# First layer of a four-layer graph network aggregated inside the stage that builds its count matrices

### What does this kernel compute?

```python
agg = segment_sum(x[src], dst, 3125)
x = layernorm(x + relu((x + agg) @ new_w.T + lin_b))            # layer 0; new_w comes from a small GRU
x = layernorm(x + relu(segment_sum(where(type2 == 0, x[src] @ Wd.T + bd, x[src] @ Wc.T + bc), dst) + x @ Ws.T + bs))
for _ in range(2):                                              # layer 2, then a layer norm
    x2 = 0.5 * x2 + 0.5 * segment_sum(x2[src] * edge_sim, dst) / deg   # edge_sim: cosine of edge_attr and a question
x = layernorm(x + gru_cell(segment_sum(x[src] @ Wm.T + bm + embed[type9], dst), x))
```

### What was edited?

The pass of layer 0 goes away. In its place `first_layer(b)` on PE multiplies each block, as it stands evicted in SBUF (`st_c`), with the features: 25 x 3 matmuls of 125 columns and three with the identity that add x itself. It runs at the head of iteration `b + 3`, before `route`, and waits until all of the block is evicted. ACT copies the result of each block to `hT`. The features are split once, early in the building stage (ACT and DVE at `i` 0 and 1). To make room the edge-feature buffers become two instead of three, the similarity block is staged and stored in fifths through seven slots, and a block is evicted in ten sets (three and two columns of the block in turn) instead of nine. The second part of the edge list is loaded by SP instead of ACT, behind the first two edge-feature loads and x. After the building stage x is loaded again into `xb`, and all five linear parts of layer 0 come before the pass of layer 1, which starts with the layer norms' results. The transposes of `counts` and `xb` move to the second group of that pass; the one of the input x is dropped.

```diff
-        L0, L1A, L1B, L2A, L2B, L3 = range(6)
-        PASSES = [(COUNT, xs3[0]), (COUNT, xs3[1]), (CTRL, xs3[1]), (SIM, xa), (SIM, xb), (COUNT, xs3[0])]
+        L1A, L1B, L2A, L2B, L3 = range(5)
+        PASSES = [(COUNT, xs3[1]), (CTRL, xs3[1]), (SIM, xa), (SIM, xb), (COUNT, xs3[0])]
         FIRST, LAST = -4, NC + 2
...
             for i in range(FIRST, LAST):
                 n = i + 4
                 if n < NC:
-                    if n >= 3:
-                        sp.wait_ge(S["dots_done"], 2 * (n - 2))
+                    if n >= 2:
+                        sp.wait_ge(S["dots_done"], 2 * (n - 1))
                     for lo, hi in ((0, 112), (112, B)):
-                        sp.dma_start(attr_buf[n % 3][lo:hi, 0:JS[n], :], attr_dram(n)[lo:hi]).then_inc(attr_in[n % 3], 16)
-                if n == 8:
+                        sp.dma_start(attr_buf[n % 2][lo:hi, 0:JS[n], :], attr_dram(n)[lo:hi]).then_inc(attr_in[n % 2], 16)
+                if n == 1:
                     sp.dma_start(xa[0:B, :, :], x.rearrange("(b p) d -> p b d", p=B)).then_inc(S["ld_x"], 16)
+                    for k, a in enumerate((dst, src, ty2, ty9)):
+                        for c, w in PARTS[1]:
+                            sp.dma_start(ei[:, k, AT[c]:AT[c + w]].rearrange("p (c j) -> p c j", j=JS[c]), edge_dram(a, c, w)).then_inc(S["ld_edges2"], 16)
                 b = i - 3
                 if b == NB - 1:
                     sp.wait_ge(S["dots_done"], 2 * NC)
                     for k in range(2):
-                        sp.wait_ge(row_out[k], 48 * 3)
-                    for k in range(EARLY):
-                        load(0, 0, k)
+                        sp.wait_ge(row_out[k], 32 * 3)
+                    for k in range(SLOTS_S):
+                        sp.wait_ge(sim_out[k], 16 * (FIVES * NB // SLOTS_S - 1))
                 if 0 <= b < NB:
-                    sp.wait_ge(S["set_out"], 2 * SETS * (b + 1))
+                    for k in range(FIVES):
+                        sp.wait_ge(S["set_out"], 2 * (SETS * b + 2 * k + 2))
+                        u = b * FIVES + k
+                        sp.dma_start(dense_b[SIM][b][:, k * GW:(k + 1) * GW], st_s[u % SLOTS_S][:, :, :].rearrange("p s n -> p (s n)"))\
+                            .then_inc(sim_out[u % SLOTS_S], 16)
                     for m in range(2):
                         sp.dma_start(dense_b[m][b], st_c[b % 2][:, m, :, :].rearrange("p s n -> p (s n)")).then_inc(row_out[b % 2], 16)
-                    sp.dma_start(dense_b[SIM][b], st_s[b % 2][:, :, :].rearrange("p s n -> p (s n)")).then_inc(row_out[b % 2], 16)
+            for k in range(SLOTS_S):
+                sp.wait_ge(sim_out[k], 16 * len(range(k, NB * FIVES, SLOTS_S)))
             for k in range(2):
-                sp.wait_ge(row_out[k], 48 * len(range(k, NB, 2)))
+                sp.wait_ge(row_out[k], 32 * len(range(k, NB, 2)))
             sp.sem_inc(S["built"], 1)
+            sp.wait_ge(S["l0_done"], NB)
+            sp.dma_start(xb[0:B, :, :], x.rearrange("(b p) d -> p b d", p=B)).then_inc(S["ld_x0"], 16)
+            for k in range(EARLY):
+                load(0, 0, k)
             sp.wait_ge(S["dots_done"], 2 * NC)
             sp.wait_ge(S["nov_ready"], 1)
             over_n = sp.value_load(nov_i[0:1, 0:1], min_val=0, max_val=E)
...
             act.dma_start(q_bc[:, :], quest.partition_broadcast(B).rearrange("p a d -> p (a d)")).then_inc(S["ld_q"], 16)
-            for o, i in small[0:4]:
-                act.dma_start(o, i).then_inc(S["ld_w"], 16)
-            for n, a in enumerate((dst, src, ty2, ty9)):
-                for c, k in PARTS[1]:
-                    act.dma_start(ei[:, n, AT[c]:AT[c + k]].rearrange("p (c j) -> p c j", j=JS[c]), edge_dram(a, c, k)).then_inc(S["ld_edges2"], 16)
-            for o, i in small[4:]:
+            for o, i in small:
                 act.dma_start(o, i).then_inc(S["ld_w"], 16)
             act.wait_ge(S["w_small"], 1)
...
                     last.then_inc(S["square_done"], 1)
 
             def evict(b, sets):
                 if sets[0] == 0 and b >= 2:
-                    act.wait_ge(row_out[b % 2], 48 * (b // 2))
+                    act.wait_ge(row_out[b % 2], 32 * (b // 2))
+                    act.wait_ge(S["l0_done"], b - 1)
                 for k in sets:
-                    lo, hi = 3 * k, min(NB, 3 * k + 3)
-                    turn = b * SETS + k
-                    ps = bank_sets[turn % 2]
-                    act.wait_ge(S["set_done"], turn + 1)
+                    u, part = b * FIVES + k // 2, slice(3 * (k % 2), 3 + 2 * (k % 2))
+                    lo, hi = GB * (k // 2) + part.start, GB * (k // 2) + part.stop
+                    if k % 2 == 0 and u >= SLOTS_S:
+                        act.wait_ge(sim_out[u % SLOTS_S], 16 * (u // SLOTS_S))
+                    ps = bank_sets[k % 2]
+                    act.wait_ge(S["set_done"], b * SETS + k + 1)
                     nc.scalar.copy(st_c[b % 2][:, :, lo:hi, :],
                                    ps[:, 0:hi - lo, B:3 * B].rearrange("p c (m n) -> p m c n", n=B)).then_inc(S["set_out"], 1)
-                    nc.scalar.copy(st_s[b % 2][:, lo:hi, :], ps[:, 0:hi - lo, 0:B]).then_inc(S["set_out"], 1)
+                    nc.scalar.copy(st_s[u % SLOTS_S][:, part, :], ps[:, 0:hi - lo, 0:B]).then_inc(S["set_out"], 1)
 
             for i in range(FIRST, LAST):
                 if 0 <= i - 3 < NB:
-                    evict(i - 3, range(4, SETS))
+                    evict(i - 3, range(5, SETS))
                 n = i + 1
                 if 0 <= n < NC:
                     act.wait_ge(S["norm_in"], n + 1)
@@ -464,6 +491,9 @@
                     if b >= 2:
                         act.wait_ge(S["hot_full"], 2 * (b - 1))
                         act.wait_ge(S["feat_done"], b - 1)
+                    if b >= 2:
+                        act.wait_ge(S["l0_done"], b - 1)
+                        nc.scalar.copy(hT[:, (b - 2) * B:(b - 1) * B], acc0).then_inc(S["h_out"], 1)
                     for h, batch in enumerate(batches(b)):
                         nc.scalar.copy(fields(b, h), slots[:, 0:6, b % 2, batch.start:batch.stop].unsqueeze(3).to_broadcast([128, 6, len(batch), 4]))
                     nc.scalar.copy(ftab[:, b % 2, :, 0], slots[:, CTL, b % 2, :])
@@ -476,7 +506,7 @@
...
@@ -487,11 +517,17 @@
                         nc.scalar.activation(gru[:, k:k + 1], gi_ps[:, k:k + 1], ACT.Sigmoid, bias=gru[:, 6 + k:7 + k]).then_inc(S["gru_rz"], 1)
                     act.wait_ge(S["gru_t"], 1)
                     nc.scalar.activation(gru[:, 4:5], gru[:, 3:4], ACT.Tanh).then_inc(S["gru_n"], 1)
-                k = i + 1
+                k = i
                 if 0 <= k < 16:
-                    if k >= 2:
-                        act.wait_ge(S["wt_used"], k - 1)
-                    act.dma_start(wtr[:, k % 2, :], wt[:, k * 1024:(k + 1) * 1024]).then_inc(S[f"wt_in{k % 2}"], 16)
+                    if k >= 1:
+                        act.wait_ge(S["wt_used"], k)
+                    act.dma_start(wtr, wt[:, k * 1024:(k + 1) * 1024]).then_inc(S["wt_in"], 16)
+                if i == 0:
+                    act.wait_ge(S["ld_x"], 16)
+                    nc.scalar.copy(xs_a[:, 0, :, :], xa[0:B, :, :]).then_inc(S["xs_hi"], 1)
+                if i == 1:
+                    act.wait_ge(S["xs_rest"], 1)
+                    nc.scalar.copy(xs_a[:, 1, :, :], x_t).then_inc(S["xs_mid"], 1)
                 n = i + 1
                 if 0 <= n < NC:
                     w = JS[n]
...
                     nc.scalar.copy(fq[:, n % 2, 0:ALL, 0:w, :], sim3[:, n % 2, :, 0:w].unsqueeze(3).to_broadcast([B, 3, w, 4]))\
                         .then_inc(S["fq_done"], 1)
                 if 0 <= i - 2 < NB:
-                    evict(i - 2, range(0, 4))
+                    evict(i - 2, range(0, 5))
 
             def transposed(turn):
                 for c in range(7):
                     act.wait_ge(S["t_ready"], turn * 7 + c + 1)
                     lo, hi = c * 4, min(NB, c * 4 + 4)
-                    to = countsT[0:FN, :] if turn == 1 else xT
+                    to = countsT[0:FN, :] if turn == 0 else xT
                     nc.scalar.copy(to[:, lo * B:hi * B], tp[(turn * 7 + c) % 2][0:to.shape[0], 0:(hi - lo) * B]).then_inc(S["t_free"], 1)
...
+            USED = {L1B: 0, L2A: G, L2B: 2 * G, L3: 3 * G}
 
             def group_out(n, g, to):
 
                 act.wait_ge(S["piece_used"], G * (n * G + g + 1))
-                if n == L0 and g == 0:
+                if n == L1A and g == 0:
                     act.wait_ge(S["built"], 1)
                 if n != L1A and USED[n] + g > 0:
...
                     for s in range(NB):
                         if bucket_of(s) not in batch:
                             continue
-                        turn = b * SETS + s // 3
-                        if s % 3 == 0 and turn >= 2:
+                        five, at_five = divmod(s, GB)
```

(152 more changed lines are left out.)

50 lines of the change are left out of this document (28 added, 22 removed).

### What does the profiler show before the change?

How to read it: one execution, slowest core, us unless ns; L and a number is a source line. 1 busy time by engine, 2 the same in 40 slices (tenths; PEclk the granted TensorE clock), 3 DMA queues, 4 the chain that set the end, 5 groups by cost and what they waited for, 6 DMA issues and landing times.

```text
span 1515.6 us, 21852 instructions
## 1 busy us (share of the span) xinstructions
PE 1196.2 (79%) x8769; PEld 858.7 (57%) x8769; DVE 800.2 (53%) x972; ACT 589.7 (39%) x2248; POOL 158.2 (10%) x163
## 2 busy tenths in 40 slices
PE   0126778776676665777999999999999999999994
PEld 0114555554454443455767666777766666666672
DVE  1679999999999999994334000121100022422233
ACT  0637788887887877663000100000000000003223
POOL 0103132231312313210000000000000000000000
PEclk9997778788887877889999999999999999999997
DMA  5315765655645534347555566547788788754430
GB/s 102 91 43 165 219 238 168 233 213 171 240 161 196 198 129 170 137 175 264 169 173 168 171 192 191 170 149 236 257 294 295 275 289 285 275 170 128 128 112 17
DMA packets 137030, 282.49 MB, mean 186 GB/s; under 512 B 18587, under 2 KB 90000, under 8 KB 130698
## 3 DMA queue, kind: packets, MB, share of 16 engines
q1 hardware_dynamic: 121524, 270.54, 52.7%
q10 hardware_dynamic: 15374, 10.12, 3.1%
HBM read 199.03 MB, written 81.60 MB: 185 GB/s over the span
## 4 chain that ended last, share of the span: by engine, by line
PE 51%; DVE 36%; ACT 4%; issue 2%; DMA 1%; POOL 1%; SPq 0%; ACTq 0%; DVEq 0%
PE banks L716 44%; DVE arena L966 8%; DVE arena L964 8%; DVE arena L932 5%; DVE arena L997 4%; DVE arena L928 2%; DVE arena L921 2%; ACT arena L527 1%; PE banks L729 1%; DVE r_t L923 1%; DVE arena L941 1%; DVE r_t L947 1%; PE banks L769 1%; DMA sim_sum<-arena 1%; PE banks L770 1%
## 5 line engine op out<-in xcount | busy, mean ns | idle before, releaser
L716 PE MATMUL banks<-arena 125*128 125x375 bf16 (+3 forms) x3500 | 549.2, 316 | 22.8 <-ACT arena L527 18.3
L716 PEld LDWEIGHTS banks<-arena 125*128 125x128 bf16 (+1 forms) x3500 | 382.7, 110 | 183.5 <-ACT arena L527 26.2
L623 PE MATMUL banks<-arena 128*128 128x375 bf16 x650 | 235.3, 373 | 88.6 <-issue 65.1
L445 ACT CAST arena<-banks 128x750 bf16<-128x750 f32 (+1 forms) x225 | 167.7, 745 | 91.2 <-PE banks L626 88.1
L527 ACT COPY arena<-banks 128x375 f32<-128x375 f32 (+1 forms) x60 | 22.2, 423 | 442.0 <-PE banks L716 442.0
L625 PE MATMUL banks<-arena 128*128 128x125 bf16 x650 | 159.6, 246 | 0.0
L626 PE MATMUL banks<-arena 128*128 128x125 bf16 x650 | 159.4, 245 | 0.0
L966 DVE TENSOR_TENSOR arena<-arena,countsT 128x4992 bf16<-128x4992 bf16 (+2 forms) x50 | 138.0, 2759 | 1.7
L964 DVE TENSOR_TENSOR arena<-iota,countsT 128x4992 bf16<-128x4992 bf16 (+2 forms) x50 | 138.1, 2761 | 1.5 <-PE cnt L630 1.5
L716 PE MATMUL banks<-arena,xa 125*128 125x375 f32 x500 | 133.9, 426 | 4.2 <-ACT arena L527 4.2
L603 PE MATMUL gx<-arena 125*128 125x364 bf16 x425 | 78.2, 340 | 69.7 <-DVE arena L932 69.7
(11 more groups left out here) (198 smaller groups left out, 1502.7 us busy)
## 6 DMA issues: line engine op xcount, KB each, us to landing
arena<-sim_sum SPq DMA_DIRECT2D x50, 1562.5 KB, 6.5
arena<-count_all SPq DMA_DIRECT2D x75, 781.2 KB, 4.4
sim_sum<-arena SPq DMA_DIRECT2D x25, 1562.5 KB, 8.8
arena<-in_edge_attr SPq DMA_DIRECT2D x24, 952.0 KB
count_all<-arena SPq DMA_DIRECT2D x25, 781.2 KB, 3.4
count_ctrl<-arena SPq DMA_DIRECT2D x25, 781.2 KB, 5.1
arena<-count_ctrl SPq DMA_DIRECT2D x25, 781.2 KB, 4.4
countsT<-in_L_gnn_wt_w ACTq DMA_DIRECT2D x16, 512.0 KB, 7.1
```

The costliest lines, as they stand in the source:

```text
L445: nc.scalar.copy(st_c[b % 2][:, :, lo:hi, :], ps[:, 0:hi - lo, B:3 * B].rearrange("p c (m n) -> p m c n", n=B)).then_inc(S["set_out"], 1)
L623: nc.tensor.matmul(to[:, 0:3 * B].rearrange("p (k n) -> p k n", n=B), hot[:, SRC, i, :], hot[:, HI:CTL + 1, i, 0:B], start=first, stop=Fal ...
L716: last = nc.tensor.matmul(acc[h][:, 0:HALF[h]].rearrange("p (b n) -> p b n", n=B), lhs, piece[:, lo:hi, r, :], start=(s == 0 and p3 == 0), ...
```

### What were the times without the change?

| what | value |
|---|---|
| time, median of 3 (lowest, highest) | 1520.38 us (1518.8, 1520.77) |
| profiled execution: time, span | 1517.49 us, 1515.6 us |
| busy over the span: PE, DVE, ACT, POOL | 79%, 53%, 39%, 10% |
| block of the building stage, 380.10 to 403.78 us: PE, DVE, ACT busy | 15.93, 23.28, 19.60 of 23.68 us |
| mean granted clock of TensorE in that block, share of full | 0.86 |
| passes, 760 to 1000 us: granted clock | 1.00 |

### What was expected?

VectorE was taken to pace while the matrices are built, TensorE at full clock afterwards. Terms -84 + 43 + 12 - 3 = -32 gave 1488 us, range 1452 to 1532; faster 0.70, same 0.05, slower 0.25.

### What happened to the run time?

The edit cost 1.4% of the run time.

The kernel with the change takes 1537.24 us (median of four runs, 1535.85 to 1550.34) against 1519.59 us before (1518.69 to 1520.77): ratio 1.0136, 95% interval 1.0092 to 1.018. It is 1.4% slower, clear of the noise, and lies above the range that was given. The profiled execution spans 1534.0 us against 1515.6 us.

What follows compares the result with a forecast made beforehand.

Steps and rivals of the forecast that it cites:

- 84 gained after the building stage: After the building stage: layer 0's pass goes, second group starts about 754 instead of 841.57; with 3 us for transposes, -84 us.
- some 52 lost in it: Building stage and start: +43 for the block loop, +12 for splitting x on VectorE, -3 at the start.
- the loop that it named: Building stage: first_layer between last eviction and route; 4.4 + 10.2 + 10.4 = 25.0 us, plus about 0.5.
- its two largest terms: -84 us after the building stage and +43 us for the longer block loop in it.
- The step that failed: Building stage: a block's loop grows by 1.8 us over 23.68, evictions at 10.4 us, about 0.5 added for extras.
- 43 forecast: Building stage: 1.8 us more per block, times 24, gives +43 us.
- The rival that was named: Block loop grows 5 us, from TensorE's lower clock or evictions waiting for slots: 120 us, about 1565; slower 0.25.
- the bare layer norms: After the reload of x: five layer norms with splits, no longer covered, 8.6 us each.
- The reload of x: After the last block's store lands: x is loaded again, about 6 us, estimated.
- a last piece of 4.2: After the five layer norms: a last piece of 4.2 and its eviction, ending at about 754.
- The start: Start: VectorE's 36.40 us idle behind ScalarE's edge loads goes, but the third edge-feature load queues on SP: -3 us.

### Why was the prediction wrong?

The forecast was 32 us less, from 84 gained after the building stage and some 52 lost in it; the kernel became 17.7 us slower. The mechanism was the right one, and the loop that it named is the one that grew; its two largest terms were mis-sized, both the same way.

**The main cause: first_layer stands in series in the block loop.** `first_layer` must wait for a block's last eviction (ScalarE's copy out of PSUM), `route` stands behind it in TensorE's order, and ScalarE needs `route` before it can go on to the dot products and the next evictions. In one block of the trace after the change, from 372.6 to 399.9 us, VectorE had finished the step that the next `route` needs at 394.7, and `route` began at 404.2, right behind `first_layer`. So the matmuls, cheap in themselves, lie in a loop that goes from ScalarE to TensorE and back: 4.4 us of `first_layer` + 9.8 from `route` to ScalarE's last small copy + 0.6 of waiting for TensorE + 12.4 of evictions + 0.1 = 27.3 us for that block, where VectorE alone had paced it with 23.7. With the same matmuls put behind `route` and nothing left out, the block took 24.1 us and the kernel 1473.2 us: the place, not the work, cost 64 us, more than the whole slowdown. There VectorE's 23.3 us of work almost fill the block again.

**The step that failed: the loop was put at 1.8 us over the old block, and it was 3.6 in that block (3.1 on average).** `first_layer` was sized right (4.4 us, by the rate of the `route` matmuls), and so was the work between `route` and the evictions (10.2 forecast, 9.8 measured). The evictions were not. The forecast carried 10.4 us over from nine sets of three columns and added 0.5 for the tenth set, the copy to `hT` and the single weight buffer together; ten sets of three and two took 12.4, in that block and on average. In alternating sets of unequal size TensorE must fill a set of three while ScalarE clears a set of two, and ScalarE waits about 0.4 us for each pair. The kernel before with nothing but these sets shows it: 11.9 us of evictions on average instead of 10.6, with the same work of ScalarE in them. A smaller part is waits for slots, the buffers through which the similarity block is stored: with the stores issued ahead of the next edge-feature load these waits are gone, and the evictions took 12.1 us. By itself the longer eviction cost 5 us in all, since VectorE covered it; in the new loop little covers a wait: taking away 11.4 us of slot waits brought 11 us.

Over the stage, 43 forecast became 82. Some 68 of that are 22 blocks at 3.1. Another 13 are the last two blocks, which the forecast counted like the others (3.6 for both). There no edges are left to rank, and before the change these blocks took only 12.7 and 11.0 us; now they take 20.2 and 16.8, because the matmuls that build the next block stand behind `first_layer` and the next evictions wait for them:

```profile
762.40 4.37 PE L683 MATMUL banks<-arena 125*128 125x125 bf16 x75 [1.17 <-ACT arena L474]
767.92 0.79 ACT L472 CAST arena<-banks 128x750 bf16<-128x750 f32 x1 [5.57 <-PE banks L666]
```

Putting `first_layer` behind `route` does not help these two (17.3 and 16.8 us).

**The rival that was named (TensorE's lower clock, or evictions waiting for a slot whose store stands behind the edge-feature load) is a small part.** TensorE's granted clock was 0.87 in that block and 0.86 in the block before the change that the forecast was read from; over 21 blocks it was 0.88 and 0.80. The slot waits are real, and removing them by the order of the stores brought 11 us (1526.4 us), well under the 84 us that the stores' share of the chain of waits suggests. A share of the chain is not what its removal brings when another wait ends just behind it.

**The gain after the building stage was 72 us, not 84.** The pass is gone, and the bare layer norms cost 8.65 us a group, as forecast (8.6). The reload of x was put at 6 us, an estimate with no row behind it, and took 18.7. Its 125 lanes ran at about 109 GB/s with the DMA engines 0.3 busy, as the stretch from 780 to 810 us of the changed kernel shows (40 slices of 0.75 us; the reload is the run of threes).

```profile
DMA  9999993300133343333333333336799999963127
GB/s 360 458 408 400 400 383 150 44 0 14 43 100 105 109 131 109 109 108 109 107 109 109 109 109 109 108 109 119 226 281 206 208 333 372 367 199 112 62 46 153
```

The Trainium skill ("DMA: Bandwidth & Descriptors", section "Why a DMA increments its semaphore by 16 and not by 1") says that a transfer uses the largest number of engines up to 16 that divides the slowest dimension of both its ends, which for 125 lanes is 5. The trace agrees roughly: 5 of 16 is 0.31, and the busy share is 0.3 to 0.4. Split into 112 and 13 lanes, in the kernel that issues its stores first, the wait from issue to the first layer norm fell from 18.5 to 12.2 us and the kernel from 1526.4 to 1520.6 us. The windows rows while x is read, as one transfer in the changed kernel and in two parts (the last two numbers are DMA share and GB/s; the share adds up the times of packets and can pass 1 where they overlap):

```profile
791.00:799.00 8.00, 4.48 (x20) 4.18 (x20) 0.56 (x3) 0.00 (x0) 0.00 (x0) 0.69 0.36 109
779.00:785.00 6.00, 3.09 (x13) 2.79 (x14) 1.45 (x7) 0.00 (x0) 0.00 (x0) 0.64 1.08 226
```

The share tripled and the rate only doubled, and the matrix pieces read right behind in packets of 1250 bytes reach over 360 GB/s: that the 512-byte packets of x hold the rate down is likely, and no run here changes them alone. The same split in the changed kernel itself could not be told from no gain; in that trace the reload was issued 6.8 us later, with 23.7 us of slot waits instead of 11.4 ahead of it.

The second part of the miss is 4.4 us. The layer norms ended at 848.3 us; with a last piece of 4.2 and about 1 for its eviction the second group would have begun at 853.5, and it began at 857.9. All five linear parts of layer 0 stand ahead of the pass in TensorE's order, and the fourth group's first VectorE steps release the fifth, so the pass began at 836.6 us and ran its first group in one piece of 20.5 us instead of following the layer norms piece by piece. That is read from the trace; no run changed this order. The stores had landed 5.6 us sooner after the last eviction than forecast, which gave part of this back.

**The start brought nothing (3 us forecast).** ScalarE did start early (its first activation at 10.8 us instead of 44.4), but the third edge-feature load then waited behind the edge loads on SP's queue, and ScalarE for it, 31.5 us. Ranking of the second chunk began at 96.8 us after the change and at 96.9 before.

What stays open: whether even sets, which need another place for `first_layer`'s column of the sixth PSUM bank, would bring the loop down by the 1.2 us that the uneven ones add. It was not tried in the changed kernel.

### What carries over to other kernels?

Before putting work into another engine's idle time, write down the loop that it closes: which wait releases it, what stands behind it in the same engine's order, and who needs that. TensorE was idle for a third of a block in the kernel before, and 4.4 us of added work, with the uneven sets that came with it, made a block about 3 us longer ahead of `route` and 0.4 behind it. When a loop becomes serial, every part that slack used to hide (set sizes, slot reuse, the order on a DMA queue) has to be sized anew, and the blocks at the end, where less work is left to hide behind, apart from the others; and size a reload by a transfer of the same lanes and row length, not by its bytes.

### What did the runs show that was not expected?

A transfer of 125 lanes moved 1.56 MB at 109 GB/s, with the engines 0.3 busy; in parts of 112 and 13 lanes its data was there 6 us sooner. And the times of the changed kernel spread from 1535.85 to 1550.34 us over four runs, three of them within 2.7 us, against 1526.02 to 1527.68 with the stores issued first; whether the slot waits make that spread is not shown.
